# Where POOL's sends to the experts' lists stand in a slot

**Trace summary.** One profiled execution on the slowest core, in us unless ns is written; L12 is line 12 of the kernel. 1 busy time (PEld: TensorE's weight loads), 2 busy tenths in 40 slices (PEclk: granted clock), 3 DMA queues, 4 the chain that ended last, 5 costly groups with the idle time before them and its releaser, 6 DMA issues.

```text
span 631.1 us, 18436 instructions
## 1 busy us (share of the span) xinstructions
PE 481.8 (76%) x5770; PEld 396.6 (63%) x5770; DVE 469.4 (74%) x1417; ACT 399.6 (63%) x767; POOL 336.7 (53%) x486
## 2 busy tenths in 40 slices
PE   4488888778877887858877776558579999999960
PEld 1277677666666666646665665455358888888840
DVE  4258999998899999977877878575566666666644
ACT  2257777766777677644666653346669888888840
POOL 2213554355346444525777775755041888878842
PEclk9998999998999999976889986777879999999985
DMA  3453433444354455322543500344132453534349
GB/s 100 109 126 80 115 103 98 96 99 109 96 100 97 98 103 102 95 72 60 109 101 94 130 31 22 116 132 122 27 103 48 93 95 82 96 72 91 45 128 273
DMA packets 166703, 61.09 MB, mean 97 GB/s; under 512 B 116547, under 2 KB 163415, under 8 KB 166628
## 3 DMA queue, kind: packets, MB, share of 16 engines
q1 hardware_dynamic: 161968, 51.65, 36.1%
q0 software_dynamic: 4640, 8.48, 4.9%
q10 hardware_dynamic: 20, 0.01, 0.0%
HBM read 28.40 MB, written 23.28 MB: 82 GB/s over the span
## 4 chain that ended last, share of the span: by engine, by line
PE 31%; DVE 23%; issue 19%; POOL 13%; SPq 4%; ACT 4%; DMA 3%; DVEq 1%; POOLq 0%; ACTq 0%
PE bank L1311 8%; PE bank L1324 7%; DVE p_lo L356 3%; POOL listed L537 3%; DVE O_tok L887 3%; DVE m_bf L902 2%; POOL results L617 2%; POOL rstd L526 2%; PE bank L1160 2%; DVE st L794 2%; POOL p_lo L356 2%; PE bank L1151 2%; PE bank L1288 1%; SPq L408 1%; PE bank L1269 1%
## 5 line engine op out<-in xcount | busy, mean ns | idle before, releaser
L680 ACT ACTIVATE p<-bank 128x512 f32<-128x512 f32 x128 | 76.2, 595 | 60.8 <-PE bank L1255 26.2
L991 DVE TENSOR_TENSOR h_lo<-h,h_hi 128x512 f16<-128x512 f32 x112 | 77.3, 692 | 42.7 <-ACT h_hi L745 41.7
L902 DVE TENSOR_REDUCE m_bf<-bank 128x4 bf16<-128x512 f32 x128 | 86.9, 679 | 22.4 <-PE bank L1269 21.3
L1324 PE MATMUL bank<-W_hi,h_hi 128*128 (+1 forms) x448 | 83.1, 222 | 13.7 <-DVE h_lo L991 13.7
L617 POOL DMA_INDIRECT results<-y_sb,row_info x80 | 79.3, 991 | 19.4 <-issue 17.6
L356 POOL TENSOR_TENSOR p_lo<-p,p_hi 128x512 f16<-128x512 f32 x48 | 56.7, 1181 | 56.2 <-ACT p_hi L685 55.9
L537 POOL DMA_INDIRECT listed<-rows_of,row_no x64 | 63.9, 998 | 38.9 <-DVE row_no L875 23.5
L685 ACT ACTIVATE p_hi<-p 128x512 f16<-128x512 f32 x128 | 80.6, 630 | 5.5
L1324 PE MATMUL bank<-W_lo,h_hi 128*128 (+1 forms) x448 | 82.7, 222 | 0.0
L1324 PE MATMUL bank<-W_hi,h_lo 128*128 (+1 forms) x448 | 82.7, 222 | 0.0
L742 ACT ACTIVATE h<-bank 128x512 f32<-128x512 f32 x112 | 66.7, 596 | 23.7 <-PE bank L1311 18.9
(11 more groups left out here) (198 smaller groups left out, 1367.0 us busy)
## 6 DMA issues: line engine op xcount, KB each, us to landing
k_rows<-k_parts SPq DMA_DIRECT2D x32, 256.0 KB, 2.7
Ks<-k_rows SPq DMA_DIRECT2D x128, 64.0 KB
ctx_in<-in_ctx SPq DMA_DIRECT2D x16, 256.0 KB, 3.2
Qs<-q_rows SPq DMA_DIRECT2D x128, 32.0 KB
w_in<-in_L_ffn_experts_w SPq DMA_DIRECT2D x16, 256.0 KB, 4.3
yt<-results SPq DMA_DIRECT2D x16, 256.0 KB, 5.2
x_all<-in_x SPq DMA_DIRECT2D x16, 128.0 KB, 2.7
q_rows<-q_parts SPq DMA_DIRECT2D x16, 128.0 KB, 2.0
```

The costliest lines, as they stand in the source:

```text
L680: act.activation(p32[:, s % 2, :], T_ps[s % 2][:, :], ACT.Exp, scale=XSCALE).then_inc(exp_done, 1)
L902: dve.tensor_reduce(m_bf[:, slot, :], M_ps[s % 2][:, :].rearrange("p (n k) -> p n k", k=SK), AX.X, ALU.max).then_inc(max_done, 1)
L991: dve.tensor_tensor(h_lo[k % RING][:, :], h32[k % RING][:, :], h_hi[k % RING][:, :], ALU.subtract).then_inc(hlo_done, 1)
L1324: last = pe.matmul(y[:, t * D:t * D + D], hh[k % RING][:, cols], ww[:, w(c)], start=(first and c == 0 and t == 0 and m == 0), stop=(end an ...
```

**Old kernel.**

- median of 3 runs: 634.56 us (634.42 to 635.3)
- the profiled execution: 632.83 us, span 631.1 us
- TensorE (PE) busy: 481.8 us, 76%
- DVE busy: 469.4 us, 74%
- ScalarE (ACT) busy: 399.6 us, 63%
- POOL busy: 336.7 us, 53%
- sends (L537): 64, 63.9 us busy
- low parts on POOL (L356): 48, 56.7 us busy; 55.9 us idle before them, for ScalarE's `p_hi`

**Task.**

```python
x = x + xattn(layernorm(x), ctx, ctx, ...)     # 16 heads of 8, softmax, Wo, then a layer norm with gamma and beta
x = x + attn(layernorm(x), ...)                # one head of 128, causal, softmax
# the feed-forward part, on layernorm(x) as 4096 tokens:
shared = silu(x_flat @ w1.T) @ w2.T            # hidden width 512
top_k_gates, top_k_idx = top_k(x_flat @ gate_w.T, 2)
gates = softmax(top_k_gates)                   # of the two chosen, zero elsewhere
x = x + shared + sum over e of gates[:, e] * (silu(x_flat @ ew1[e].T) @ ew2[e].T)
```

**Modification.** POOL's sends of a slot are issued at the end of the slot instead of at its beginning, that is behind the slot's low part and roots; and in the table `SENT` halves 12 to 15, which had one send in nearly every slot, have one in slot 0, two each in slots 1 and 3, one or two in slot 6 and (12 to 14) one in slot 7. In half 11 both sends stand in slot 6. Halves 16 to 18 keep their numbers. The order of the sends and their number per half stay the same.

```diff
-SENT = {HALVES - 5: (0, 0, 0, 0, 0, 0, 1, 1), HALVES - 4: (1,) * 8, HALVES - 3: (1,) * 8, HALVES - 2: (1,) * 8,
-        HALVES - 1: (1, 1, 1, 1, 1, 1, 0, 0), HALVES: (2, 2, 2, 1, 1, 1, 3, 1), HALVES + 1: (1, 1, 1, 0, 0, 0, 2, 1),
+SENT = {HALVES - 5: (0, 0, 0, 0, 0, 0, 2, 0), HALVES - 4: (1, 2, 0, 2, 0, 0, 2, 1), HALVES - 3: (1, 2, 0, 2, 0, 0, 2, 1),
+        HALVES - 2: (1, 2, 0, 2, 0, 0, 2, 1), HALVES - 1: (1, 2, 0, 2, 0, 0, 1, 0), HALVES: (2, 2, 2, 1, 1, 1, 3, 1), HALVES + 1: (1, 1, 1, 0, 0, 0, 2, 1),
         HALVES + 2: (0, 5, 0, 0, 0, 0, 0, 0)}
@@
             def step(h, r):
                 for s in range(UNITS):
-                    for m in range(SENT[h][s] if isinstance(h, int) and h in SENT else 0):
-                        send_next()
                     back, hb = (s - 1) % UNITS, h if s else h - 1
                     if back in ON_POOL and valid(hb):
                         low_part(pool, hb, back)
@@
                         pool.tensor_tensor(xb[:, :, :], x_all[:, two_tiles(h), :],
                                            bcast[:, 3:4, :].broadcast_to([P, 2, D]), ALU.add).then_inc(xb_done, 1)
+                    for m in range(SENT[h][s] if isinstance(h, int) and h in SENT else 0):
+                        send_next()
```

**Estimate beforehand.** POOL was taken to bound each half from the pooled result to its end, sends there paid in full. 1.0 + 1.3 + 1.3 + 1.25 - 0.2 = 4.65 us off 634.56 gave 629.9 us, range 628.7 to 633.4.

**After the run.** New time over old: 0.995, so faster.

The changed kernel takes 631.1 us in the median of its runs, the kernel before 633.97 us beside it: a ratio of 0.995, interval 0.993 to 0.997, or some 2.9 us less (1.8 to 4.6). The ratio leaves out two slow runs of the changed kernel (635.16 and 635.25 us); without them its median is 630.6 us. Forecast were 629.9 us and 4.65 less. The profiled execution took 632.08 us for a span of 630.3 us.

The account below looks back on a forecast made before the run.

Parts of the forecast that it names:

- The old place: Send between x1 and low part 4 on POOL, paid in full; removing it gains 1.0, 1.3, 1.3 us, halves 12 to 14.
- The new place: Third send ahead of low part 1, hidden until unit 3's exponential; 0.2 us charged in all.
- signs: In POOL's timeline: low part 4 directly after x1, ScalarE's 14.3 us wait for low parts down by about 3 to 4.
- Rival D: Halves 12 to 15: low part 1 becomes the last wait; 3.75 us slower, 638.3 us; chance 0.08.
- The list that the prediction wrote out: POOL's order in a half: one send moves from ahead of low part 4 to ahead of low part 1, halves 12 to 15.
- the lower end of the forecast's sum: Total gain if the roots' additions stay slow in halves 12 to 14: 3.25 us.
- Half 15: No gain: unit 6's exponential waited 4.03 us for TensorE's scores there, not for POOL.
- Half 16: One send fewer ahead of root y: 1.25 us earlier, and everything up to the feed-forward part follows.
- Rival C: Weights' loads and DVE's low halves set the feed-forward start, not root y; gain 3.4, 631.2 us; chance 0.13.
- The sum: 1.0 + 1.3 + 1.3 + 1.25 - 0.2 = 4.65 us gained over halves 12 to 16, giving 629.9 us.
- Rivals B and E: B: new wait in halves 12 to 14, 633.3 us, chance 0.13; E: sends' place does nothing, 634.6, chance 0.06.

Follow-up runs that it names:

- e8_again: Second run of the kernel before with six idle TensorE multiplications at the start of halves 13 to 15; 633.33 us beside 633.57, ratio 0.999.
- before_again: The kernel before, without any edit, profiled a second time; 636.84 us.
- e2_tail: The kernel before with the sends' new place in halves 16 and later only, its table SENT kept; 634.11 us beside 633.74, ratio 0.999.
- e4_two_ahead: The changed kernel with one send fewer in slot 1 of halves 12 to 15, the four issued in half 17; 631.74 us, ratio 0.995 to the kernel before.
- e10_spread: The changed kernel with two sends ahead of low part 1, none ahead of low part 6, the rest in halves 16 to 18; 623.31 us, 0.983 of before.
- e1_steady: The kernel before with the change in halves 11 to 15 only; 631.61 us beside 633.74, ratio 0.996.
- e3_whole: The whole change run again, beside its two parts; 631.3 us beside 633.74 of the kernel before, ratio 0.997.
- e5_no_pair: The changed kernel without the sends between x1b and low part 6, seven moved to halves 17 and 18; 627.35 us, 0.990 of the kernel before.
- e6_four_ahead: The changed kernel with one send moved from slot 3 to slot 1 in halves 12 to 15; 637.17 us, ratio 1.003 to the kernel before.
- e9_after_fill: The changed kernel with six idle TensorE multiplications at the start of halves 13 to 15; 631.38 us beside 633.57 of the kernel before, 0.996.
- e8_fill: The kernel before with six idle TensorE multiplications at the start of halves 13 to 15; 633.16 us beside 634.92, ratio 0.997.

**Why the prediction was right, and where its size was off.**

**The old place: right.** The send ahead of low part 4 cost 1.27, 1.25 and 1.58 in halves 12 to 14 (the last with some of the clock in it); the forecast had 1.0, 1.3 and 1.3. Low part 4 follows x1 directly, and unit 6's wait fell from 2.45 to 1.14. It also held that root x1's addition goes back to 0.20. The Trainium skill (SBUF — State Buffer, Who interferes with whom), by which the second of a DVE instruction with two SBUF inputs and a GpSimd one that reads SBUF is held up until the first is done, agrees with half 13 of e8_again, where the addition again falls together with a DVE low part and ends with it; which of the two came second can't be told from starts 0.01 us apart (POOL, then DVE):

```profile
342.31 0.74 POOL L524 TENSOR_TENSOR vpe<-mv,eps 128x2 f32<-128x2 f32 x1
```
```profile
342.32 0.68 DVE L356 TENSOR_TENSOR p_lo<-p,p_hi 128x512 f16<-128x512 f32 x1
```

**The new place: the term that was mis-sized.** The prediction charged 0.2 for the third send in four halves. It cost 0.55, 0.33 and 0.76 in halves 12 to 14. The failed step is that of taking the room ahead of unit 3 for granted from one profile. In half 14 unit 3 was late because the clock had fallen, and with the clock up it is ready as low part 1 ends (before_again). Half 13, for which the prediction shows no row, is alike: the room was 1.37 in the first profile, behind an early fall, and 0.09 in e2_tail without one; after, the send makes unit 3 a whole send late. In half 12 the room of 1.13 was real, and unit 3 came 0.24 later (7.03 to 7.27 behind unit 0; forecast 0.12), but unit 4 came 0.55 later (10.67 in e4_two_ahead, 11.22): the engines behind didn't swallow the delay, as the prediction allowed them to, they enlarged it. Of its signs, two came out against it: unit 3 now waits for POOL, which was to show it wrong, and ScalarE's wait for POOL's low parts fell by 0.3 and not by 3 to 4. Rival D did not come true all the same, because in half 13 0.92 of 1.26 is made up for before unit 4.
The list that the prediction wrote out holds for halves 13 and 14 only. In half 12 no send stands ahead of root x2 any more, so it is that one, not the one from ahead of low part 4, that makes three. In half 15 a send comes to stand ahead of low part 6, where none was; low part 6 waits 1.00 for ScalarE behind it, so it costs nothing there. And the lower end of the forecast's sum adds up to 3.3, not 3.25, which changes nothing.

**Half 15: nothing forecast, 0.7 to 1.2 gained.** In four of the five profiles with two sends ahead of low part 1 and no idle multiplications (before, before_again, e2_tail, e4_two_ahead) the clock fell early in half 15, in the fifth (e10_spread) 2.6 us ahead of it; in the six with three or four (after, e1_steady, e3_whole, e5_no_pair, e6_four_ahead, e9_after_fill) it fell only late. It did not fall for less time: in half 15 of before and of after alike the clock stands at 0.50 for 17.1 us in all. Windows of 1 us in half 15, before and then after:

```profile
368.00:369.00 1.00, 1.00 (x37) 1.00 (x34) 0.42 (x2) 0.97 (x2) 0.92 (x1) 1.00 0.00 0
369.00:370.00 1.00, 1.00 (x6) 0.64 (x6) 0.79 (x9) 0.11 (x1) 0.92 (x1) 0.75 0.00 0
370.00:371.00 1.00, 1.00 (x10) 0.87 (x9) 0.00 (x0) 0.89 (x3) 0.90 (x3) 0.50 0.20 67
```
```profile
368.00:369.00 1.00, 1.00 (x12) 0.81 (x10) 0.73 (x9) 0.43 (x1) 0.84 (x2) 1.00 0.00 0
369.00:370.00 1.00, 1.00 (x24) 0.97 (x22) 0.27 (x4) 0.79 (x3) 0.89 (x3) 1.00 0.09 29
370.00:371.00 1.00, 1.00 (x14) 0.99 (x11) 1.00 (x2) 0.97 (x3) 0.81 (x2) 1.00 0.12 38
```

Measured is the difference, 0.68 (36.57 to 35.89, e1_steady). As an estimate, an early fall costs half 15 some 0.95 (36.57 to 35.62, e8_fill), and the third send 0.27 (35.62 to 35.89), since unit 6 waits for TensorE there; but e8_fill also has the idle multiplications, and its clock is down for 13.7 us and not 17.1, so no run separates the two. Why the fall is late with three sends is open: TensorE waits 1.76 for low part 6 ahead of half 15 before, and 1.78 after, and in e4_two_ahead, where the fall is early, 1.78 as well.

**Half 16: right.** Root y came 1.17 to 1.31 earlier (e1_steady's 35.89 to 34.72 and 34.58; forecast 1.25), and the part behind it moved along: 30.56 to the feed-forward part, 0.2 more than before. Rival C, a hidden tail, fails by this; the time of e2_tail could not show it.

**The sum** in halves of the same mark: 4.1 for the old place, less 1.6 for the new one, 0.95 - 0.27 + 1.17 in half 15 and 16, and 0.2 lost behind: some 4.1 us. That is near the forecast's 4.65, but by luck in part, as errors offset each other: the third send was 1.7 dearer (1.64 + 0.27 - 0.2), the old place paid 0.5 more, and the clock of half 15 gave, by the estimate above, nearly 1 us that the forecast had not reckoned with. The clock in half 13, which fell early in the two profiles of before and in none of the change, is left out of this; e2_tail shows that it need not fall there.

**What stays open.** The times give 2.9 and 2.4 us (intervals 1.8 to 4.6 and 0.6 to 3.6), a microsecond or two less than the profiled stretches. Executions of one kernel spread from 630.0 to 639.8 us, and where the clock falls differs between them, with a microsecond for each half; and from the feed-forward part on two profiles of the changed kernel took 197.9 and 194.8, two of before 196.3 and 196.2. From root y of half 16 to the feed-forward part the profiles spread from 30.2 to 32.3. Which of it makes the difference these runs can't tell. Rivals B and E are out: the steady part alone gave 2 us (ratio 0.994 to 0.999), and in the table halves 12 to 14 gave 2.5. The median of 631.1 happens to be rival C's number (631.2); the traces show that it is not C's way.

**What to carry to other kernels.**

A gap between two rows of one profile is room only if what ends it isn't itself late by chance; look at the granted clock of that stretch before you put an instruction into it, and at a second profile. An in-order queue has places with different prices: here a send costs 1.25 ahead of low part 4, some 0.6 for each of the pair ahead of low part 6 (halves 12 to 15 are 4.46 shorter without seven of them), 0.3 to 0.8 as the third ahead of low part 1, and 1.2 or more as the fourth. In halves 16 to 18, as e10_spread places them, the sends cost next to nothing (26.15 from root x1 of half 16 to the feed-forward part, 26.00 after). So moving sends out of the dear places altogether (e10_spread, 10.3 us) was worth three times as much as moving one from one dear place to another. Compare stretches with the same work, not spans, where executions of the same kernel differ by more than the change.

**What the runs showed of the hardware.**

TensorE's granted clock fell from 1.00 to 0.50 (2.4 to 1.2 GHz) in different halves in two profiles of the same kernel (in half 14 of before, not of before_again), and an early fall cost a half about 1 us (half 13 of the old list 24.25 and 23.15, half 14 23.26 and 22.31). With idle multiplications in one wait the clock fell all the same, only later in the half, and that cost 0.8 (half 13 of e8_fill 23.92, 23.15 without a fall), 2.2 (of e9_after_fill 24.40, 22.23 after) or nothing (half 14 of e8_fill 22.23, 22.31 without). An indirect DMA of 128 rows occupied POOL for 0.96 to 0.98 us in the median of a profile (0.95 to 1.47 in all), and behind another one it started 0.30 after that one's end: 1.26 a send, in whatever slot. POOL's addition on two numbers a partition took 0.20 alone and 0.66 to 0.74 beside a DVE low part.
